# Issuing the first feed-forward loads inside the last attention sequence, and the first token's column on ScalarE

**Profiler page.** How to read it: one execution, slowest core, us unless ns; L and a number is a source line. 1 busy time by engine, 2 the same in 40 slices (tenths; PEclk the granted TensorE clock), 3 DMA queues, 4 the chain that set the end, 5 groups by cost and what they waited for, 6 DMA issues and landing times.

```text
span 2891.0 us, 45902 instructions; the slowest of 8 cores (2886.0 to 2891.0 us)
## 1 busy us (share of the span) xinstructions
PE 2794.0 (97%) x13745; PEld 1303.5 (45%) x13745; DVE 2276.2 (79%) x2913; ACT 1666.2 (58%) x2331; POOL 533.3 (18%) x1049
## 2 busy tenths in 40 slices
PE   7999999999999977999999999999999999999997
PEld 2444444444444433444444444444444444444443
DVE  0554666686687779998988989989989989989880
ACT  3554554433343356566666667666766666666653
POOL 0100100010000001122222223222223222222221
PEclk9999999999999988999999999999999999999999
DMA  9854667565454343366466565556556555655546
GB/s 211 246 181 140 214 212 222 171 217 171 127 186 171 124 111 88 106 167 172 139 175 172 142 166 164 155 155 174 157 156 156 160 168 148 169 169 145 146 140 181
DMA packets 256788, 475.14 MB, mean 164 GB/s; under 512 B 86160, under 2 KB 102800, under 8 KB 248224
## 3 DMA queue, kind: packets, MB, share of 16 engines
q1 hardware_dynamic: 212112, 352.65, 39.3%
q0 software_dynamic: 26000, 52.43, 11.5%
q10 hardware_dynamic: 18432, 67.12, 6.0%
HBM read 381.91 MB, written 92.28 MB: 164 GB/s over the span
## 4 chain that ended last, share of the span: by engine, by line
PE 88%; DVE 5%; issue 3%; DMA 1%; ACT 1%; SPq 1%; POOL 0%; DVEq 0%; ACTq 0%; POOLq 0%
PE ps L693 29%; PE ps L672 27%; PE ps L592 8%; PE ps L623 8%; PE ps L529 7%; PE ps L520 7%; DVE H L892 2%; DVE hs L839 1%; PE ps L608 1%; DMA wst<-wk 1%; DVE HQ L872 1%; PE ps L536 1%; SPq L349 0%; PE ps L705 0%; DVE small L801 0%
## 5 line engine op out<-in xcount | busy, mean ns | idle before, releaser
L672 PE MATMUL ps<-XQ,w1r 128*128 128x512 bf16 x4096 | 936.0, 382 | 8.3 <-DVE hs L839 8.1
L693 PE MATMUL ps<-w2r,HQ 128*128 128x512 fp8e4 x4096 | 923.9, 379 | 3.8 <-ACT ob L1013 3.5
L892 DVE SCALAR_TENSOR_TENSOR H<-hs,convw,H 128x512 f32<-128x512 f32 (+1 forms) x1024 | 699.0, 744 | 0.9 <-ACT H L1104 0.3
L672 PEld LDWEIGHTS ps<-XQ,w1r 128*128 128x128 fp8e4 x4096 | 401.8, 98 | 494.0 <-issue 25.5
L693 PEld LDWEIGHTS ps<-w2r,HQ 128*128 128x128 bf16 x4096 | 401.0, 98 | 482.6 <-issue 7.7
L1127 ACT ACTIVATE H<-H,convb 128x512 f32<-128x512 f32 x512 | 340.4, 712 | 341.9 <-DVE H L892 341.5
L839 DVE TENSOR_TENSOR hs<-ps,sxb 128x1024 f32<-128x1024 f32 x256 | 311.9, 1218 | 114.7 <-PE ps L672 112.0
L1104 ACT ACTIVATE H<-hs,convw 128x512 f32<-128x512 f32 x512 | 338.8, 709 | 66.7 <-DVE hs L839 31.2
L445 POOL COPY hs<-carry 128x4 f32<-128x4 f32 x192 | 171.3, 892 | 957.8 <-DVE H L892 957.8
L905 DVE TENSOR_TENSOR macc<-macc,abuf 128x1024 f32<-128x1024 f32 x240 | 292.1, 1217 | 4.9 <-ACT abuf L1137 4.8
L872 DVE TENSOR_TENSOR HQ<-H,sqb 128x2048 int16<-128x2048 f32 x128 | 291.9, 2280 | 2.9 <-ACT sqb L1091 2.8
(11 more groups left out here) (89 smaller groups left out, 2116.9 us busy)
## 6 DMA issues: line engine op xcount, KB each, us to landing
w2r<-w2q_s SPq DMA_DIRECT2D x512, 256.0 KB, 3.1
w1r<-w1q_s SPq DMA_DIRECT2D x256, 256.0 KB, 2.7
xres<-x SPq DMA_DIRECT2D x64, 512.0 KB, 4.3
stage<-w1t SPq DMA_DIRECT2D x32, 1024.0 KB, 7.1
x_s<-x2b ACTq DMA_DIRECT2D x64, 512.0 KB, 3.8
stage<-w2t SPq DMA_DIRECT2D x32, 1024.0 KB, 6.5
ob<-x_s POOLq DMA_DIRECT2D x64, 512.0 KB, 7.9
y<-ob ACTq DMA_DIRECT2D x64, 512.0 KB, 3.6
```

What stands on the lines that cost most here:

```text
L672: mm = e.matmul(bank(2 * half + c), w1r[k % 8][:, cd * 256 + c * 128:cd * 256 + (c + 1) * 128], XQ[u % 2][:, cd * 512:(cd + 1) * 512], sta ...
L693: mm = e.matmul(bank(4 + 2 * q + h), HQ[:, c * 512 + tok:c * 512 + tok + 128], wc[:, h * 512:(h + 1) * 512], start=(c == 0), stop=(c == NH ...
L892: e.scalar_tensor_tensor(o[:, 0:m], hv[:, c * 514 + k:c * 514 + k + m], convw[:, 3 * ch + k:3 * ch + k + 1], o[:, 0:m], OP.mult, OP.add).t ...
```

**Starting point.**

- time, median of 3 (lowest to highest): 3220.61 us (2891.37 to 3421.32)
- profiled execution: own time, span: 2892.56 us, 2891.0 us
- spans of the 8 cores: 2886.0 to 2891.0 us
- busy share TensorE, VectorE, ScalarE, GpSimd: 97%, 79%, 58%, 18%
- mean granted TensorE clock of the cores: 0.988 to 0.990

**Computes.**

```python
# per sequence: T = 2048, D = 1024, H = 4096
Q, K, V = x @ Wq, x @ Wk, x @ Wv
a = softmax(causal(Q @ K.T / sqrt(D))) @ V
x = layernorm(x + a)
h = act_quant(x) @ weight_quant(w1).T      # tokens to 8-bit levels, weights to -1, 0, 1
h = silu(depthwise_conv1d(h, conv_w, kernel=3, padding=1) + conv_b)
y = act_quant(h) @ weight_quant(w2).T
out = layernorm(x + y)
```

**Modification.**

- SyncE issues the transposed loads of units 0 and 1 and of the first token, and the first seven weight loads, at tiles 50 to 52 of attention (the last sequence's third to fifth tile) rather than behind the last tile. Their waits go along; xq0 gets memory of its own, and the row of zeros that is stored behind the last token has a tile of its own (zrow).
- On TensorE the transposes that spread the token scales of unit 0 come ahead of the last tile's values product, and the product is issued right before the first pair. VectorE computes unit 0's scales one tile earlier.
- The first token's column of each of the first 16 pairs is scaled on ScalarE, ahead of that pair's other work, instead of on VectorE. The last tile's normalization on ScalarE comes behind the first of these columns.
- The last tile's quantized tokens are stored at step 4 instead of step 1.

```diff
+    zrow = SB("zrow", 8, BF16)
...
-    xq0 = at("xq0", [128, ND * 16], BF16, oE + 14400)
+    xq0 = at("xq0", [128, ND * 16], BF16, oL + 32768)
...
@@ -316,6 +317,31 @@
                 e.dma_start(d_xq[t * 128:(t + 1) * 128, :], xq2[t % 2][:, :]
                             ).then_inc(slot("xqo", t)[0], 16)
 
+
+
+            def load_w1(P):
+                if P < 8:
+                    w.wait_ge(S["pA"], 3 * NT)
+                    w.wait_ge(*slot("pst", P // 2 * 2))
+                    w.wait_ge(*slot("pst", P // 2 * 2 + 1))
+                else:
+                    w.wait_ge(S["pF1"], P - 7)
+                e.dma_start(w1r[P % 8][:, :], d_w1q[P % NP]).then_inc(slot("w1", P)[0], 16)
+
+            def load_xq(u):
+
+                if u == LASTU:
+                    w.wait_ge(DS["xqz"][0], 16)
+                for t in range(4 * u + 3, min(4 * u + 5, NTT)):
+                    w.wait_ge(*slot("xqo", t))
+                if u >= 2:
+                    w.wait_ge(S["pF1"], NP * (u - 1))
+                else:
+                    w.wait_ge(S["pA"], 3 * NT)
+                e.dma_start_transpose(XQ[u % 2][:, :].rearrange("p (c t) -> p c t", t=512),
+                                      d_xq[512 * u + 1:512 * u + 513, :]
+                                      ).then_inc(slot("xqi", u)[0], 16)
+
             next_piece = 0
             for t in range(NTT):
                 if t >= 2:
@@ -330,25 +356,20 @@
                     load_piece(next_piece)
                 if t >= 2:
                     store_xq(t - 2)
+                if t == 3 * NT + 2:
+                    load_xq(0)
+                elif t == 3 * NT + 3:
+                    e.dma_start_transpose(xq0[:, :].rearrange("p (c t) -> p c t", t=16),
+                                          d_xq[0:16, :]).then_inc(DS["xq0"][0], 16)
+                    load_xq(1)
+                elif t == 3 * NT + 4:
+                    for n in range(7):
+                        load_w1(n)
...
+            w.wait_ge(S["gInit"], 2)
+            e.dma_start(d_xq[NTT * 128:NTT * 128 + 1, :].rearrange("o (p k) -> (o p) k", k=8),
+                        zrow[:, :]).then_inc(DS["xqz"][0], 16)
...
-
-            w.wait_ge(S["pA"], 3 * NT)
-            w.wait_ge(*slot("pst", 14))
-            w.wait_ge(*slot("pst", 15))
-            e.dma_start(d_xq[NTT * 128:NTT * 128 + 1, :].rearrange("o (p k) -> (o p) k", k=8),
-                        carry[:, 0:4].bitcast(BF16)).then_inc(DS["xqz"][0], 16)
-            load_xq(0)
-            w.wait_ge(S["vTern"], 96)
-            e.dma_start_transpose(xq0[:, :].rearrange("p (c t) -> p c t", t=16), d_xq[0:16, :]
-                                  ).then_inc(DS["xq0"][0], 16)
-            load_xq(1)
-            for n in range(7):
-                load_w1(n)
             for n in range(STEPS):
                 if n + 7 < NPAIR:
                     load_w1(n + 7)
-                if n == 1:
+                if n == 4:
                     store_xq(NTT - 1)
...
                 if P < NP:
-                    w.wait_ge(S["vC0"], P + 1)
+                    w.wait_ge(S["aC0"], P + 1)
...
@@ -632,11 +641,15 @@
                 if t in (NT + 1, 2 * NT + 1):
                     means(t // NT - 1)
                 fillers(before)
+                if t == NTT:
+                    break
                 if t >= 1:
                     values(t - 1)
                 fillers(behind)
 
             for what, k in steps_b():
+                if what == "F1" and k == 0:
+                    values(NTT - 1)
                 if what in ("F1", "sx", "Tm", "bc"):
...
@@ -658,7 +671,7 @@
 
                         w.wait_ge(DS["xq0"][0], 16)
                         w.wait_ge(S["aRing"], len(RA))
-                        w.wait_ge(S["vC0"], k - 1)
+                        w.wait_ge(S["aC0"], k - 1)
                         for c in range(2):
...
@@ -817,15 +830,6 @@
                 e.tensor_scalar(sxm[:, 0:n], sxa[:, 4 * u:4 * u + n], 1.0 / 127.0, mean1,
                                 OP.mult, OP.mult).then_inc(S["vSx"], 1)
 
-            def first_token(P):
-
-                w.wait_ge(S["pC0"], P + 1)
-                w.wait_ge(S["aSx"], 1)
-                w.wait_ge(S["gInit"], 4)
-                e.tensor_scalar(carry[:, :].rearrange("p (c k) -> p c k", k=2)
-                                [:, 2 * P:2 * P + 2, 1], bank(6 + P % 2)[:, 0:2], sx0, None,
-                                OP.mult).then_inc(S["vC0"], 1)
-
             def pair_out(P):
...
@@ -919,20 +923,20 @@
                 for kind, m in slot_pieces(t):
                     if kind == "Q":
                         ternary(m)
+                if t == NTT:
+                    break
                 if t >= 1:
                     attention_out(t - 1)
                 if t in (NT, 2 * NT):
                     mean_sum(t // NT - 1)
-
-            w.wait_ge(S["gInit"], 1)
-            w.wait_ge(S["vMean"], 8)
-            unit_scales(0)
+                if t == NTT - 1:
+                    unit_scales(0)
+
+            attention_out(NTT - 1)
             for n in range(STEPS):
                 j, k = divmod(n, NP)
                 if k == 3 and 1 <= j <= LASTU + 1:
                     hidden_scales(j - 1)
-                if n < NP:
-                    first_token(n)
                 if n < NPAIR:
                     pair_out(n)
                 if n == 0:
...
@@ -1073,14 +1077,14 @@
                         magnitudes(m)
             w.wait_ge(DS["c"][3], 16)
             w.wait_ge(DS["c"][4], 16)
-            x_norm(NTT - 1)
 
...
                 if u == 0:
-                    e.copy(sx0, bank(2 * half)[:, 0:1])
+                    w.wait_ge(S["vTern"], 96)
+                    e.copy(sx0, bank(2 * half)[:, 0:1]).then_inc(S["aSx0"], 1)
                 m = 511 if u == LASTU else 512
                 e.copy(sxb[u % 2][:, 0:m], bank(2 * half, 2)[:, 1:m + 1]).then_inc(S["aSx"], 1)
...
 
+            def first_token(P):
+
+                w.wait_ge(S["pC0"], P + 1)
+                w.wait_ge(S["aSx0"], 1)
+                w.wait_ge(S["gInit"], 5)
+                e.activation(carry[:, :].rearrange("p (c k) -> p c k", k=2)
+                             [:, 2 * P:2 * P + 2, 1], bank(6 + P % 2)[:, 0:2], AF.Copy, scale=sx0
+                             ).then_inc(S["aC0"], 1)
+
             token_scales(0)
+            first_token(0)
+            x_norm(NTT - 1)
             for n in range(STEPS + 2):
+                if n + 1 < NP:
+                    first_token(n + 1)
                 if n < NPAIR:
                     hv = hs[n % 2]
                     w.wait_ge(S["vE"], n + 1)
```

More of the change, by code:

```diff
@@ L199, in build_program @@
     oL = oP + 8192
-    assert oL + 32768 <= nc.sbuf_top, (oL + 32768, nc.sbuf_top)
+    assert oL + 33024 <= nc.sbuf_top, (oL + 33024, nc.sbuf_top)
     XT = [at(f"XT{k}", [128, ND * T], BF16, R[k]) for k in range(2)]
@@ L240, in build_program @@
         "pHead pRing pS pA pMean pSx pF1 pTm pBc pF2 pY pC0 "
-        "vCast aCast vInit vS vL vU vE vT vM vF vQ vSx vC0 vTern vMean "
-        "aHead aRing aS aN aTap aSilu aSx aSq aMax aYe aY1 aY2 aY aAbs "
+        "vCast aCast vInit vS vL vU vE vT vM vF vQ vSx vTern vMean "
+        "aHead aRing aS aN aTap aSilu aSx aSx0 aC0 aSq aMax aYe aY1 aY2 aY aAbs "
         "gInit gFill gSave gN gM gY").split()
@@ L400, in _ @@
             e.memset(carry[:, :], 0.0).then_inc(S["gInit"], 1)
+            e.memset(zrow[:, :], 0.0).then_inc(S["gInit"], 1)
             ov = onlyb[:, :].rearrange("p (c k) -> p c k", k=2)
```

**Predicted.** The prediction had TensorE idle 21.2 us behind late weight loads, then VectorE setting the pace (busy 65.74 of 66 us). 24 + 2 - 1.5, about 24.5 us off 2892.56, gave 2868 us, range 2856 to 2889.

**Outcome.** New time over old: 0.9938, so faster.

| | before | changed |
|---|---|---|
| median of 20 (lowest to highest) | 3034.77 us (2890.72 to 3421.32) | 2873.17 us (2869.91 to 3353.41) |
| ratio, 95% interval | | 0.9938 [0.9917, 0.9958] |
| ratio in a second comparison, run later | 2894.16 us (11 runs) | 2872.31 us (5 runs): 0.9926 [0.9914, 0.9938] |
| profiled execution, spans of the cores | 2886.0 to 2891.0 us | 2869.2 to 2902.1 us |

In some executions of both kernels some cores run at a lower granted clock for a long time, and the ratios leave these out, all but the changed kernel's profiled one of 2903.72 us, in which cores 6 and 7 ran at a granted clock of 0.82 from 27 to 235 us, so that core 5 is shown here. The kernel is 0.6 to 0.7% faster, 18 to 21 us (20 us in the first comparison without the 2903.72 us).

The account below looks back on a forecast made before the run.

Parts of the forecast that it names:

- The gap, 24 us: Between attention's last values product and the feed-forward part: first scaling on VectorE moves from 1032.55 to about 1008.6, 24 us earlier.
- The term that the sum left out: At attention's end: the prediction kept the last values product ending at 1004.38 us and counted no wait ahead of it.
- The first token's column, 2 us: First 16 feed-forward pairs: each column taken from VectorE gives at most 0.21 us, 3.4 us in all; 2 counted for overlap.
- The last tile's normalization, 1.5 us: After the first scaling: the normalization ends later and makes VectorE wait one or two microseconds, counted as 1.5 against the gain.
- The loads among the attention tiles: Attention tiles: moved issues might hold back residual and weight-stage loads, giving about 2897 us; little room given, slower at 0.04.

**Why the prediction was right in its mechanism and too high in its sum.**

The forecast was 24.5 us off 2892.56 us, 2868 us. In a first comparison of the two kernels the ratio was 0.9938, 18 us, and the changed kernel's median 2873.17 us; in a second one the ratio was 0.9926, 21 us. The main cause of the measured gain is the one forecast: the first loads of the feed-forward part no longer stand behind the last attention tile in SyncE's queue. With these loads moved alone the kernel before became 18.2 us faster (2894.52 to 2876.32 us), and with them put back alone the changed kernel lost its gain (2894.38 us).

- **The gap, 24 us: right.** The prediction had the first feed-forward product follow the last values product (attention's last product on TensorE) at once. From the end of that product to the first scaling on VectorE it was 28.2 us on the core that the prediction read and is 4.0 us after; over the eight cores, counted from the product's last matmul, it was 25.8 to 28.7 us and is 4.4 to 4.5 us, 21 to 24 us less. (The 3.61 us that the prediction gives to a unit are those of one pair's 16 matmuls.) TensorE's new order is part of that: with the loads alone TensorE still waited 4.1 us behind the product for the scales of the first unit, and the first scaling came about 3 us later than in the changed kernel.
- **The term that the sum left out: the step that failed.** The prediction took the values product to end where it had ended, and moved only what follows. But the change puts the transposes of the first unit's scales ahead of that product, and VectorE has these scales ready only behind its part of the previous tile's normalization. TensorE waits 2.8 us there, and on most cores the granted clock then drops for a while (0.50 in 998 to 1000 us on one of them); the product's last matmul starts 2.3 to 4.0 us later. With the scales issued one tile earlier, and nothing else changed, the product was back at its old place on seven of eight cores and the kernel took 2868.83 us, 25.7 us off the kernel before. That this is about the forecast sum is in part luck, as the sum also holds 2 us for the column that the time does not show. The diff showed the new order, and the trace of the kernel before had a wait of 4.1 us for the same scales.
- **The first token's column, 2 us: sized right in the pairs, not seen in the time.** The prediction had VectorE's chain shift as a whole when the column leaves it. A pair's period fell from 5.04 to 4.92 us, but with the column back on VectorE the kernel took 2872.23 us beside 2872.31 us. In the profiles the gain is 1.3 us at the 13th pair and 1 us in the mean at the last, no more than the spread between cores, and the clock at the last values product, better on four cores with the column on VectorE, stands against 0.7 us of it. What becomes of the rest stays open.
- **The last tile's normalization, 1.5 us: about right.** VectorE waited 1.01 us for it on core 5.
- **The loads among the attention tiles: harmless, as argued.** The two large transposed loads and the weight loads hold SyncE's queue for 7.1, 4.8 and 4.1 us, and TensorE was busy for 98.51 of 100 us there, against 98.50 before, at a DMA share of 0.72 against 0.50. With the loads moved alone the last values product started as long after the first as before (919.5 to 919.6 us).
- **The range** of 2856 to 2889 us held the first comparison's median, 2873.17 us. It did not hold the changed kernel's profiled execution, 2903.72 us: two of its cores ran some 34 us behind the others at the last values product, behind a granted clock of 0.82 from 27 to 235 us, long before the first moved load at 803 us, so this is not the change's doing.

**What to carry to other kernels.**

Where an engine sits idle between two stages because in-order loads stand behind the last stage's stores, look for the earliest point at which their targets are free, and issue them there, if queue and buffers have slack. When work is moved ahead of something on the critical engine, ask when its own inputs are ready: a piece of 0.7 us put in front of a product cost up to 4 us here, because its producer on another engine had not moved far enough; one more tile removed the cost. And where an engine is busy 65.74 of 66 us in a stretch, 2 us taken from it there need not show in the time: here they were no larger than the differences between cores.

**What the runs showed of the hardware.**

- A small GpSimd operation took 0.20 us or 0.92 us, by what VectorE did at its start. In the changed kernel it starts during VectorE's maximum over two tiles in on-chip memory and ends as that ends (core 5):

```profile
1050.51 1.22 DVE L909 TENSOR_TENSOR macc<-macc,abuf 128x1024 f32<-128x1024 f32 x1
...
1050.86 0.92 POOL L451 TENSOR_TENSOR hs<-carry,onlyb 128x4 f32<-128x4 f32 x1 [3.87 <-DVE H L896]
```

  In the kernel before it waited for the column and ran beside the scaling, which reads one operand from the accumulators (core 4):

```profile
1061.81 0.20 POOL L442 TENSOR_TENSOR hs<-carry,onlyb 128x4 f32<-128x4 f32 x1 [4.71 <-DVE carry L825]
```

  The Trainium skill, "SBUF — State Buffer", section "SBUF: two separate sides", says that VectorE, with two inputs from on-chip memory, and a GpSimd operation that reads that memory exclude each other from a shared pair of ports for a whole instruction. The two traces agree: of the 0.92 us, 0.87 us lie under VectorE's instruction. Little hangs on it here: later work waited for this operation 1.7 us in all, in either kernel.
- An idle time of TensorE of 2.79 us was followed by a lower granted clock on some cores (0.50 in 998 to 1000 us, and a product of 8.76 us) and not on others (1.00, and 7.07 us) of the same kernel.
